# A Mamba-2 block and a ternary FFN on eight cores: no warming products on TensorE, and the small parameter table loaded behind the first half batch of x

## The chip, the cores and the metric

The kernel runs on the 8 cores of one Trainium2 chip. Each core computes two of the sixteen sequences and needs nothing of the others. The metric is the device time of one execution in microseconds, which is that of the slowest core.

## What is computed

x has 16 sequences of 512 rows of 256 numbers. Two residual layers are applied, each between layer norms:

```python
x = x + layernorm(u + mamba2(u))        # u = layernorm(x)
x = x + layernorm(ffn(layernorm(x)))

# mamba2, per sequence
z, xBC, dt = split(u @ in_proj_w.T)                 # 512, 768, 8 columns
xBC = silu(causal_conv4(xBC, conv_w) + conv_b)
dt = softplus(dt + dt_bias); dA = exp(-exp(A_log) * dt)
S_t = dA_t * S_(t-1) + (dt_t x_t) B_t ;  y_t = S_t C_t + D x_t
y = rmsnorm(y * silu(z)) * norm_w ;  return y @ out_proj_w.T

# ffn, with both weights made ternary (-1, 0, 1) against the mean of |w|
return gelu(u2 @ T(W1).T + b1) @ T(W2).T + b2
```

## The kernel before

Rows of x are handled in tiles of 128. A half batch is two tiles (256 rows), so a core has four of them, n = 0 to 3, each with a load of its own (`x_ld[n]`). Every matrix operand is split into a high and a low part (uTh and uTl for u, wx_hi and wx_lo for the projection weights), and the products of the parts are summed.

For each half batch the start goes like this: VectorE takes statistics of x ("ln1": st, mv, ve, L714 to L721), GpSimd raises the variance to the power -1/2 ("ln1 pow": rs, L544), VectorE forms u ("u", L732), TensorE transposes it into the bank pT with four instructions ("uT", L1228), ScalarE copies pT to uTh ("uT hi", L1058), and VectorE takes the rest as uTl ("uT lo", L738). ScalarE then casts the projection weights ("w hi": wx_hi, L1039, first of three), and TensorE starts the projections before the convolution ("conv in", bank pC, L1265).

The small parameters (convolution taps and biases, biases of the FFN, norm weights, selectors, dt_bias, A_log, D) lie in one table of 128 x 77 numbers, `cols` in memory and `colp` on the chip, called the columns here. One load brings it (38.5 KB). ScalarE issues it (L1017) as its first instruction; all other loads are issued by SP, in the order x(0), x(1), the two parts of wx, wz, wdt, x(2), x(3), w1, wout, w2, b2. The first reader of the columns is "a log" (a_pos, L1048), an exponential of A_log on ScalarE. It stands ahead of the first "w hi".

"warm" is a product of a tile of ones with itself, 256 columns wide, into the bank pE (L1466), which nothing reads. There are six: five before the first transposes, one between the first and the second four transposes. The first step of the softplus chain on VectorE that writes to pE waits for all six (`dve.wait_ge(warm_ps, WARMS)`).

The order of all steps is the hand-written table ORDER. Each engine walks it from the start and issues the steps that it has a part in, so each engine's queue is the table with the other engines' steps left out. An engine works through its queue strictly in order; waits between engines are semaphores.

Of the kernel before, what the change touches and what calls it, by code (L numbers as in the profile page):

```python
# [12 lines left out]
P = 128  # L13
# [15 lines left out]
D_MODEL = 256  # L29
D_STATE = 128  # L30
SP_STEPS = 15
WARMS = 6

ORDER = [
# [5 lines left out]
    ("wdt hi", 0), ("store", 2), ("add inter", 4), ("tap0", 1), ("add inter", 0), ("tap1", 0), ("tap1", 1),  # L43
# [4 lines left out]
    ("softplus", 4), ("softplus", 5), ("softplus exp", 0), ("silu", 0), ("silu", 1), ("tap0", 6), ("tap1", 6),  # L48
    ("dt in", 0), ("silu", 2), ("z silu", 0), ("tap1", 7), ("tap0", 7), ("softplus", 6), ("store", 3),
    ("softplus", 7), ("silu", 3), ("softplus", 8), ("z silu", 1), ("sum exps", 0), ("log dt", 0), ("store", 5),  # L50
    ("conv in", 6), ("uT", 2), ("z silu", 2), ("dt", 0), ("abs sum", 1), ("z silu", 3), ("conv in", 7),
    ("x token", 0), ("softplus", 9), ("inter decay", 4), ("silu", 4), ("silu", 5), ("diff lhs", 0),
# [65 lines left out]
def build(nc, x, w_dt, w_x, w_z, w_out, w1, w2, cols, b2, out):  # L118
# [29 lines left out]
    with ExitStack() as ctx:  # L148
        def sb(name, shape, dt=F32):
            return ctx.enter_context(nc.sbuf_tensor(name, shape, dt))  # L150

        def bank(name):
            return ctx.enter_context(nc.psum_tensor(name, [P, 512], F32))

        def sem(name):
            return ctx.enter_context(nc.semaphore(name))
# [9 lines left out]
        ones = sb("ones", [P, P])  # L166
# [11 lines left out]
        wdt = sb("wdt", [P, KM, P], F32R)  # L178
# [26 lines left out]
        u = sb("u", [P, T, DM])  # L205
# [77 lines left out]
        pE = bank("pE")  # L283
# [5 lines left out]
        x_ld = [sem(f"x_ld{n}") for n in range(UN)]  # L289
# [4 lines left out]
        ones_set = sem("ones_set")  # L294
# [34 lines left out]
        dtT_ps = sem("dtT_ps")  # L329
        dtT_ready = sem("dtT_ready")  # L330
        dt_ps = sem("dt_ps")
        warm_ps = sem("warm_ps")
        sp_step = sem("sp_step")
        sp_abs = sem("sp_abs")
        sp_exp = sem("sp_exp")
# [80 lines left out]
        def run(parts):  # L416
            for name, n in ORDER:
                if name in parts:
                    parts[name](n)

        def after_last_user(eng, users, step):

            before = None
            for name, n in ORDER:
                if (name, n) == step:
                    break
                if name in users and users[name](n):
                    before = users[name](n)
            if before:
                eng.wait_ge(*before)  # L430
# [16 lines left out]
        def states(t):  # L447

            return t - t // TB
# [21 lines left out]
        def r(j):  # L471
# [8 lines left out]
        pE_users = {"dt in": lambda b: (dtT_ready, b + 1), "diff": lambda i: (exp_half, i + 1),  # L480
                    "state": lambda t: (s_ready, states(t) + 1) if t % TB < TB - 1 else None}
# [4 lines left out]
        @block.sync  # L486
        def _(sy):
            def load(dst, src, done):
                sy.dma_start(dst, src).then_inc(done, 16)

            def load_x(n):
                load(X[:, J * n:J * n + J, :], xv[n // 2, n % 2], x_ld[n])

            load_x(0)
            load_x(1)
            load(wx_f[:, 0:3], w_x[:, 0:3], w_ld["wx0"])
            load(wx_f[:, 3:6], w_x[:, 3:6], w_ld["wx1"])
            load(wz_f[:], w_z, w_ld["wz"])
            load(wdt_f[:], w_dt, w_ld["wdt"])
            load_x(2)  # L500
            load_x(3)
            load(w1_f[:], w1, w_ld["w1"])
            load(wout_f[:], w_out, w_ld["wout"])
            load(w2_f[:], w2, w_ld["w2"])
            for row in (0, 32):
                load(b2f[row:row + 1], b2, w_ld["b2"])

            def store(t):
                sy.wait_ge(ob_ready, t + 1)
                sy.dma_start(ov[t // TB, t % TB], ob[t % OUTS]).then_inc(out_st[t % OUTS], 16)  # L510

            run({"store": store})
            for j in range(OUTS):
                sy.wait_ge(out_st[j], 16 * T // OUTS)
# [3 lines left out]
        def _(pool):  # L518
# [48 lines left out]
            def wdt_low(_):  # L567

                pool.wait_ge(wdt_hi, 1)
                nc.gpsimd.tensor_tensor(wdt[:, :, NH:2 * NH], wdt_f[:], wdt[:, :, 0:NH].bitcast(F32),  # L570
                                        ALU.subtract).then_inc(wdt_ready, 1)
# [136 lines left out]
        def _(dve):  # L708
# [51 lines left out]
            def softplus(n):  # L760

                v, a, e, d, z, qq, pp = (sp[:, i] for i in (0, 1, 2, 3, 4, 5, 6))
                rc, zs, p, ds = (sps[:, i] for i in range(4))
                dt_ps_v = pG[:, 0:T * 2 * NH].rearrange("p (t a h) -> p t a h", t=T, a=2)
                if n:
                    dve.wait_ge(sp_step, n)
                if n == 0:
                    dve.wait_ge(dt_ps, B)
                    dve.wait_ge(w_ld["cols"], 16)
                    op = nc.vector.tensor_tensor(rc, dt_ps_v[:, :, 0, :],  # L770
                                                 colp[:, DTB].unsqueeze(1).to_broadcast([P, T, NH]), ALU.add)
                elif n == 1:
                    dve.wait_ge(warm_ps, WARMS)
                    op = nc.vector.tensor_tensor(v, dt_ps_v[:, :, 1, :], rc, ALU.add)
                elif n == 2:
                    dve.wait_ge(sp_exp, 1)
                    op = nc.vector.tensor_scalar(d, e, 2.0, None, ALU.add)
                elif n == 3:
                    op = nc.vector.reciprocal(rc, d)
                elif n == 4:  # L780
                    op = nc.vector.tensor_tensor(z, e, rc, ALU.mult)
                elif n == 5:
                    op = nc.vector.tensor_copy(zs, z)
                elif n == 6:
                    op = nc.vector.tensor_tensor(qq, z, zs, ALU.mult)
                elif n == 7:
                    op = nc.vector.tensor_scalar(p, qq, 1.0 / 11, None, ALU.mult)
                elif n < 12:
                    op = nc.vector.scalar_tensor_tensor(p, p, 1.0 / (25 - 2 * n), qq, ALU.add, ALU.mult)
                elif n == 12:  # L790
                    op = nc.vector.scalar_tensor_tensor(pp, p, 1.0, z, ALU.add, ALU.mult)
                elif n == 13:
                    op = nc.vector.tensor_scalar(ds, v, 0.0, None, ALU.max)
                else:
                    op = nc.vector.scalar_tensor_tensor(dts, pp, 2.0, ds, ALU.mult, ALU.add)
                op.then_inc(sp_step, 1)
# [217 lines left out]

        @block.scalar
        def _(act):
            act.dma_start(colp[:], cols).then_inc(w_ld["cols"], 16)  # L1017

            loaded = [None]
# [206 lines left out]
        def _(pe):  # L1226
# [108 lines left out]
                                 start=True, stop=True).then_inc(diff_ps, 1)  # L1335

            def abs_sums(n):
                pe.wait_ge(absum_ready[n], 1)
                after_last_user(pe, pT_users, ("abs sums", n))
                nc.tensor.matmul(pT[:, 0:1], ones[:], absum[:, n:n + 1], start=True, stop=True).then_inc(absum_ps[n], 1)  # L1340
# [117 lines left out]
                        last.then_inc(down_first, 1)  # L1458
                last.then_inc(down_ps, 1)

            def warm(n):

                pe.wait_ge(ones_set, 1)
                after_last_user(pe, pE_users, ("warm", n))
                wide = ones[:].unsqueeze(1).to_broadcast([P, 2, P])
                nc.tensor.matmul(pE[:, 0:2 * P].rearrange("p (a t) -> p a t", a=2), ones[:], wide,  # L1466
                                 start=True, stop=True).then_inc(warm_ps, 1)

            run({"warm": warm, "uT": uT, "dt in": dt_in, "dt": dt, "conv in": conv_step, "z": z, "sums": sums, "head sums": head_sums,
                 "diff": diff, "abs sums": abs_sums, "xT": x_tok, "B and G": b_and_g, "inter": inter,  # L1470
                 "intra": intra, "state": state, "gateT": gateT, "project": project, "u2T": u2T, "up": up,
                 "down": down})
# [43 lines left out]
```

## Time and profile before

| what | us |
|---|---|
| median of 3 runs | 149.23 (149.15 to 149.67) |
| the profiled execution | 149.64 |
| its span, slowest core | 147.8 |
| spans of the 8 cores | 145.5 to 147.8 |
| busy on the slowest core: PE, DVE, ACT, POOL | 128.1, 117.4, 106.2, 97.5 |
| loads and stores of one core | 6.27 MB |

PE is TensorE, PEld its loading of weights, DVE VectorE, ACT ScalarE, POOL GpSimd; SPq and ACTq are the DMA issues of SP and ScalarE. The times of a row count from the start of the span. The granted clock is a share of TensorE's full speed: 1.00 is 2.4 GHz, 0.50 is 1.2 GHz. A float32 product takes two instructions in the profile.

### The profile page before, as it was taken

The page shows a single profiled execution, that of the slowest core. Times are in us where ns is not written, and L with a number is a line of the kernel's source. Part 1 is how long each engine was busy: PE and PEld are TensorE (multiplying, and loading weights), DVE is VectorE, ACT ScalarE, POOL GpSimd, SP SyncE. Part 2 cuts the span into 40 slices and gives each one's busy share as a digit, 9 for nine tenths or more (in the row PEclk, how much of TensorE's full clock was granted, in tenths as well). Part 3 has the DMA queues.
Part 4 walks back from the last instruction along what each step waited for, and adds up shares of the span by engine and source line. Part 5 has one row for each costly group of instructions (what it writes and reads, how often), then busy time and mean ns, then how long its engine had stood idle before and what let it go on. Part 6 is the DMA issues. An engine that isn't in the chain of part 4 may idle for free.

```text
span 147.8 us, 2987 instructions; the slowest of 8 cores (145.5 to 147.8 us)
## 1 busy us (share of the span) xinstructions
PE 128.1 (87%) x949; PEld 103.5 (70%) x949; DVE 117.4 (79%) x256; ACT 106.2 (72%) x201; POOL 97.5 (66%) x129
## 2 busy tenths in 40 slices
PE   7459999577979999999998989999999999998830
PEld 5238875364857765776874767799799998887820
DVE  0385796899947989999989999999998699464952
ACT  3048699996999899999977467673929947937500
POOL 7327699694197489499969966897875947605010
PEclk9955999987999999999999999999999999999995
DMA  3999920000000000000000000000000100200202
GB/s 97 213 274 340 320 118 0 0 7 2 0 0 2 0 4 0 0 0 4 0 0 0 7 2 4 0 0 0 4 0 0 51 25 2 71 0 2 75 1 71
DMA packets 3411, 6.27 MB, mean 42 GB/s; under 512 B 578, under 2 KB 2628, under 8 KB 3140
## 3 DMA queue, kind: packets, MB, share of 16 engines
q1 hardware_dynamic: 3252, 6.04, 13.4%
q8 instruction: 8, 0.13, 0.4%
q10 hardware_dynamic: 144, 0.04, 0.2%
q14 instruction: 7, 0.06, 0.1%
HBM read 5.03 MB, written 1.05 MB: 41 GB/s over the span
## 4 chain that ended last, share of the span: by engine, by line
PE 45%; issue 16%; ACT 14%; DVE 13%; POOL 4%; DMA 3%; DVEq 1%; POOLq 1%; ACTq 0%
PE pT L1228 6%; PE pZ L1403 6%; PE pC L1425 5%; PE pC L1454 5%; PE pZ L1300 5%; PE pY L1377 4%; DMA X<-x 3%; ACT L1024 3%; PE pC L1265 3%; DVE acc L755 3%; PE pE L1334 3%; ACT sz L1090 2%; PE pG L1365 2%; DVE ve L721 2%; PE pE L1386 2%
## 5 line engine op out<-in xcount | busy, mean ns | idle before, releaser
L1207 ACT ACTIVATE w_f<-pC,colp 128x256 f32<-128x256 f32 x32 | 13.2, 473 | 8.7 <-PE pC L1425 8.0
L755 DVE SCALAR_TENSOR_TENSOR acc<-pC,colp,acc 128x510 f32<-128x510 f32 (+2 forms) x24 | 16.5, 738 | 0.9 <-ACT xbc L1079 0.5
L1425 PE MATMUL pC<-wz_hi,w_t 128*128 128x256 f32 x64 | 16.4, 294 | 0.3 <-ACT w_f L1207 0.2
L1425 PE MATMUL pC<-wz_lo,w_t 128*128 128x256 f32 x64 | 15.7, 282 | 0.0
L1454 PE MATMUL pC<-w_t,uTh 128*128 128x256 f32 x56 | 14.3, 292 | 0.3 <-DVE uTl L971 0.3
L1454 PE MATMUL pC<-w_t,uTl 128*128 128x256 f32 x56 | 13.5, 278 | 0.0
L1425 PEld LDWEIGHTS pC<-wz_hi,w_t 128*128 128x128 f32 x64 | 12.1, 190 | 1.6 <-issue 0.9
L1024 ACT ACT_TABLE_LOAD x10 | 12.8, 1283 | 0.2
L601 POOL TENSOR_TENSOR acc<-acc,xbc 128x511 f32<-128x511 f32 x10 | 12.6, 1282 | 0.0
L544 POOL TENSOR_TENSOR rsf<-vef,mhalf 128x2 f32<-128x2 f32 x4 | 3.0, 751 | 14.5 <-DVE vef L721 14.5
L1265 PE MATMUL pC<-uTh,wx_hi 128*128 128x512 f32 (+1 forms) x28 | 10.8, 392 | 1.9 <-DVE acc L755 1.8
L1425 PEld LDWEIGHTS pC<-wz_lo,w_t 128*128 128x128 f32 x64 | 12.2, 191 | 0.0
L544 POOL TENSOR_TENSOR rs<-ve,mhalf 128x2 f32<-128x2 f32 x8 | 6.9, 868 | 7.5 <-DVE ve L721 7.3
L1135 ACT ACTIVATE R<-pE 128x512 f32<-128x512 f32 x16 | 9.6, 599 | 2.9 <-PE pE L1334 2.5
L1377 PEld LDWEIGHTS pY<-xtok,R 128*64 128x64 f32 x256 | 8.1, 138 | 4.2 <-DVE R L878 2.3
L1454 PEld LDWEIGHTS pC<-w_t,uTh 128*128 128x128 f32 x56 | 10.5, 188 | 0.8 <-DVE uTl L971 0.5
L625 POOL TENSOR_TENSOR drhs<-c_rhs,colp 64x512 fp32r<-64x512 f32 x8 | 9.9, 1249 | 1.6 <-DVE c_lhs L826 1.0
L878 DVE SCALAR_TENSOR_TENSOR R<-R,bg 128x1024 f32<-128x1024 f32 x8 | 10.9, 1363 | 0.0
L1454 PEld LDWEIGHTS pC<-w_t,uTl 128*128 128x128 f32 x56 | 10.5, 188 | 0.1
L971 DVE TENSOR_TENSOR uTl<-w_f,uTh 128x512 fp32r<-128x512 f32 x10 | 7.9, 787 | 3.0 <-ACT uTh L1216 2.9
L1265 PE MATMUL pC<-uTl,wx_hi 128*128 128x512 f32 (+1 forms) x28 | 10.2, 371 | 0.0
L1377 PE MATMUL pY<-xtok,R 128*64 128x64 f32 x256 | 9.2, 225 | 0.6 <-DVE wz_f L895 0.6
(196 smaller groups left out, 435.8 us busy)
## 6 DMA issues: line engine op xcount, KB each, us to landing
w_f<-w SPq DMA_DIRECT2D x2, 1024.0 KB, 13.6
X<-x SPq DMA_DIRECT2D x4, 256.0 KB, 6.8
out<-acc SPq DMA_DIRECT2D x8, 128.0 KB, 1.8
wx_f<-w_x SPq DMA_DIRECT2D x2, 384.0 KB, 6.9
wz_f<-w_z SPq DMA_DIRECT2D x1, 512.0 KB, 8.7
wout_f<-w_out SPq DMA_DIRECT2D x1, 512.0 KB, 13.1
colp<-cols ACTq DMA_DIRECT2D x1, 38.5 KB, 4.4
b2f<-b SPq DMA_DIRECT2D x2, 1.0 KB
```

Of the source, the lines that this page charges most:

```text
L544: nc.gpsimd.tensor_tensor(rs[:, J * n:J * n + J], ve[:, J * n:J * n + J], mhalf[:], ALU.pow).then_inc(done, 1)
L601: nc.gpsimd.tensor_tensor(acc[q % RING][:, 1:L], acc[q % RING][:, 1:L], xbc[q // CH][:, q % CH, 1:L], ALU.add).then_inc(tap1_added, 1)
L625: nc.gpsimd.tensor_tensor(drhs[0:HALF_ROWS, heads], c_rhs[:, g].bitcast(F32).unsqueeze(1).to_broadcast([HALF_ROWS, NH // 2, P]), hsel.unsq ...
L755: nc.vector.scalar_tensor_tensor(acc[q % RING][:, tap:L], conv_bank(q)[:, 0:L - tap], colp[:, w:w + 1], acc[q % RING][:, tap:L], ALU.mult, ...
L878: nc.vector.scalar_tensor_tensor(Rt, Rt, F32_MAX, bg[t % J][:, 1, :].unsqueeze(1).to_broadcast([P, NH, P]), ALU.min, ALU.mult).then_inc(mi ...
L1024: nc.scalar.preload_act_table_set(table)
L1135: nc.scalar.activation(R[:, t % TB, 4 * k:4 * k + 4, :], pE[:].rearrange("p (h t) -> p h t", h=4), ACT.Exp).then_inc(exp_half, 1)
L1207: nc.scalar.activation(hf[q % 2][:, c, :], pF[q % 2][:, c * HALF:(c + 1) * HALF], ACT.Gelu, bias=colp[:, m:m + 1]).then_inc(gelu_ready, 1)
L1265: nc.tensor.matmul(conv_bank(q)[:, half], wx_hi[:, m, c, :], part[:, c, cols], start=first, stop=False)
L1377: last = nc.tensor.matmul(pY[half, cols], R[:, t % TB, h, half], xtok[t % XTOKS][:, cols], start=True, stop=True)
L1425: last = nc.tensor.matmul(pF[q % 2][:, c2 * HALF:(c2 + 1) * HALF], w1_t[:, c, m * P:(m + 1) * P], part[n % 2][:, c, :], start=(c, k) == (0 ...
L1454: last = nc.tensor.matmul(f_out(n, j), part[:, c, j * P:(j + 1) * P], w2_t[:, c, :], start=False, stop=(c, j) in last_of_bank and part is hl)
```

## The change

The six "warm" steps are taken out of ORDER, with their function, their semaphore and VectorE's wait for it; all other steps keep their order. "abs sums", which also reads the tile of ones, now waits for it itself. ScalarE waits for the first half batch of x before it issues the load of the columns.

```diff
-WARMS = 6
 ORDER = [
-    ("add tap1", 11), ("warm", 0), ("ln1", 0), ("x state", 7), ("uT hi", 0), ("store", 1), ("warm", 1), ("tap1", 10),
...
+    ("add tap1", 11), ("ln1", 0), ("x state", 7), ("uT hi", 0), ("store", 1), ("tap1", 10), ("u", 0), ("a log", 0),
...
                 elif n == 1:
-                    dve.wait_ge(warm_ps, WARMS)
                     op = nc.vector.tensor_tensor(v, dt_ps_v[:, :, 1, :], rc, ALU.add)
...
         def _(act):
+            act.wait_ge(x_ld[0], 16)
             act.dma_start(colp[:], cols).then_inc(w_ld["cols"], 16)
...
             def abs_sums(n):
+                pe.wait_ge(ones_set, 1)
                 pe.wait_ge(absum_ready[n], 1)
...
-            def warm(n):
-
-                pe.wait_ge(ones_set, 1)
-                after_last_user(pe, pE_users, ("warm", n))
-                wide = ones[:].unsqueeze(1).to_broadcast([P, 2, P])
-                nc.tensor.matmul(pE[:, 0:2 * P].rearrange("p (a t) -> p a t", a=2), ones[:], wide,
-                                 start=True, stop=True).then_inc(warm_ps, 1)
```

TensorE's queue from its start, before (line numbers of the kernel before; in brackets the semaphores that an instruction waits for):

```order
L1466 MATMUL pE<-ones 128x256 [waits ones_set] x5
L1228 MATMUL pT<-ident,u 128x128 [waits u_ready,ident_set]
L1228 MATMUL pT<-ident,u 128x128
L1228 MATMUL pT<-ident,u 128x128 [waits u_ready]
L1228 MATMUL pT<-ident,u 128x128
L1466 MATMUL pE<-ones 128x256 [waits ones_set]
L1228 MATMUL pT<-ident,u 128x128 [waits u_ready,uTl_ready]
```

and after (its line numbers are three smaller here):

```order
L1225 MATMUL pT<-ident,u 128x128 [waits u_ready,ident_set]
L1225 MATMUL pT<-ident,u 128x128
L1225 MATMUL pT<-ident,u 128x128 [waits u_ready]
L1225 MATMUL pT<-ident,u 128x128
L1225 MATMUL pT<-ident,u 128x128 [waits u_ready,uTl_ready]
```

The first transposes are now TensorE's first work, and the second four follow them with nothing between.

ScalarE's queue from its start, before:

```order
L1017 DMA colp<-cols 128x77
L1058 ACT_TABLE_LOAD
L1058 CAST uTh<-pT 128x2x256 [waits uT_ps]
L1024 ACT_TABLE_LOAD
L1048 ACTIVATE a_pos<-colp 128x16 [waits cols_ld]
L1039 CAST wx_hi<-wx_f 128x768 [waits wx0_ld]
```

and after:

```order
L1014 DMA colp<-cols 128x77 [waits x_ld0]
L1055 ACT_TABLE_LOAD
L1055 CAST uTh<-pT 128x2x256 [waits uT_ps]
L1021 ACT_TABLE_LOAD
L1045 ACTIVATE a_pos<-colp 128x16 [waits cols_ld]
```

The instructions stand in the same order; the load of the columns has a wait for x(0) ahead of it, and everything else of ScalarE is queued behind that wait.

## Rows read from the trace of the kernel before

**Rows 1.** The list of cores: span and mean granted clock of TensorE.

```profile
core 0: 146.4 us, clock 0.972
...
core 4: 147.8 us, clock 0.954
...
core 7: 147.0 us, clock 0.976
```

**Rows 2.** Timeline of core 4: start us, duration us, instruction [idle before <-released by].

```profile
0.80 0.44 ACTq L1017 DMA_DIRECT2D colp<-cols  x1
...
1.05 4.18 PE L1466 MATMUL pE<-ones 128*128 128x256 f32 x10 [1.05 <-POOL ones L519]
...
1.27 1.28 ACT L1058 ACT_TABLE_LOAD   x1 [1.27 <-PEq L1509]
...
5.40 0.75 DVE L714 BATCH_NORM_STATS2 st<-X 128x6 f32<-128x256 f32 x2 [5.40 <-DMA X<-x]
...
8.15 1.09 PE L1228 MATMUL pT<-ident,u 128*128 128x128 f32 x4 [2.91 <-DVE u L732]
...
9.03 1.06 PE L1466 MATMUL pE<-ones 128*128 128x256 f32 x2
...
9.27 0.59 ACT L1058 CAST uTh<-pT 128x512 fp32r<-128x512 f32 x1 [6.71 <-PE pT L1228]
...
11.05 1.09 PE L1228 MATMUL pT<-ident,u 128*128 128x128 f32 x4 [0.96 <-DVE u L732]
11.17 0.21 ACT L1048 ACTIVATE a_pos<-colp 128x16 f32<-128x16 f32 x1
11.29 0.81 ACT L1039 CAST wx_hi<-wx_f 128x768 fp32r<-128x768 f32 x1
...
12.25 0.55 PE L1265 MATMUL pC<-uTh,wx_hi 128*128 128x256 f32 x1
```

**Rows 3.** Timeline of core 0 (first two rows) and of core 7 (last four).

```profile
4.80 0.75 DVE L714 BATCH_NORM_STATS2 st<-X 128x6 f32<-128x256 f32 x2 [4.80 <-DMA X<-x]
...
7.54 0.67 PE L1228 MATMUL pT<-ident,u 128*128 128x128 f32 x4 [2.16 <-DVE u L732]
...
4.49 0.75 DVE L714 BATCH_NORM_STATS2 st<-X 128x6 f32<-128x256 f32 x2 [4.49 <-DMA X<-x]
...
7.23 1.09 PE L1228 MATMUL pT<-ident,u 128*128 128x128 f32 x4 [1.54 <-DVE u L732]
...
13.55 0.75 DVE L714 BATCH_NORM_STATS2 st<-X 128x6 f32<-128x256 f32 x2 [0.99 <-DMA X<-x]
...
16.86 0.41 DVE L732 TENSOR_SCALAR u<-X,mv,rs 128x256 f32<-128x256 f32 x1 [0.76 <-POOL rs L544]
```

**Rows 4.** TensorE by stretches, core 4 (three), core 0 (last): from:to, length, busy, clock, DMA share, GB/s.

```profile
8.00:9.00 1.00, 0.85 (x4) 0.53 0.98 278
...
12.00:13.00 1.00, 0.88 (x4) 0.50 1.09 324
...
30.00:60.00 30.00, 27.22 (x144) 0.94 0.01 2
...
30.00:60.00 30.00, 27.65 (x154) 1.00 0.01 2
```

**Rows 5.** DMA, core 4: q10 in 0:12; both queues in 2.5:3; packets in 6:7; issues, us to landing.

```profile
q10 hardware_dynamic: 144, 0.04, 2.9%
...
q10 hardware_dynamic: 60, 0.02, 42.3%
q1 hardware_dynamic: 57, 0.06, 32.8%
...
DMA packets 93, 0.25 MB, mean 246 GB/s; under 512 B 13, under 2 KB 13, under 8 KB 93
...
colp<-cols ACTq DMA_DIRECT2D x1, 38.5 KB, 4.4
...
wdt_f<-w_dt SPq DMA_DIRECT2D x1, 8.0 KB, 8.5
```

More of the change, by code:

```diff
@@ L31 @@
 SP_STEPS = 15
-WARMS = 6
 ORDER = [
[5 rows of a table removed]
-    ("wdt hi", 0), ("store", 2), ("add inter", 4), ("tap0", 1), ("add inter", 0), ("tap1", 0), ("tap1", 1),
[4 rows of a table removed]
-    ("softplus", 4), ("softplus", 5), ("softplus exp", 0), ("silu", 0), ("silu", 1), ("tap0", 6), ("tap1", 6),
-    ("dt in", 0), ("silu", 2), ("z silu", 0), ("tap1", 7), ("tap0", 7), ("softplus", 6), ("store", 3),
[4 rows of a table added]
+    ("uT lo", 2), ("conv in", 0), ("wdt hi", 0), ("store", 2), ("add inter", 4), ("tap0", 1), ("add inter", 0),
[4 rows of a table added]
+    ("conv in", 5), ("softplus", 4), ("softplus", 5), ("softplus exp", 0), ("silu", 0), ("silu", 1), ("tap0", 6),
+    ("tap1", 6), ("dt in", 0), ("silu", 2), ("z silu", 0), ("tap1", 7), ("tap0", 7), ("softplus", 6), ("store", 3),
     ("softplus", 7), ("silu", 3), ("softplus", 8), ("z silu", 1), ("sum exps", 0), ("log dt", 0), ("store", 5),
@@ L331, in build @@
         dt_ps = sem("dt_ps")
-        warm_ps = sem("warm_ps")
         sp_step = sem("sp_step")
@@ L1459, in down @@
                 last.then_inc(down_ps, 1)
-            def warm(n):
-                pe.wait_ge(ones_set, 1)
-                after_last_user(pe, pE_users, ("warm", n))
-                wide = ones[:].unsqueeze(1).to_broadcast([P, 2, P])
-                nc.tensor.matmul(pE[:, 0:2 * P].rearrange("p (a t) -> p a t", a=2), ones[:], wide,
-                                 start=True, stop=True).then_inc(warm_ps, 1)
-            run({"warm": warm, "uT": uT, "dt in": dt_in, "dt": dt, "conv in": conv_step, "z": z, "sums": sums, "head sums": head_sums,
+            run({"uT": uT, "dt in": dt_in, "dt": dt, "conv in": conv_step, "z": z, "sums": sums, "head sums": head_sums,
                  "diff": diff, "abs sums": abs_sums, "xT": x_tok, "B and G": b_and_g, "inter": inter,
```

15 rows, old and new, of the table ORDER are left out of this document.

## The prediction

> **What bounds the kernel now.** I read the list of cores first. The time is that of the slowest core: cores 4 and 7 take 147.8 and 147.0 us, core 0 takes 146.4 [rows 1]. The profiled run took 149.64 us around a span of 147.8, so 1.84 us lie outside the span; the median of the runs shown is 149.23.
>
> Then the start, in order of time, on core 4 [rows 2]. VectorE's row of statistics (st) is its first; it can do nothing until the first half batch of x is there, at 5.40 us. From there one chain runs without a hole: statistics, u, four transposes on TensorE (8.15, 1.09 us), the copy uTh on ScalarE (9.27), a table load that needs no data, a_pos at 11.17 (the first reader of the columns, L1048), the first weight cast wx_hi (11.29, 0.81 us), and the first projection product pC at 12.25, released by that cast. TensorE's ten warming instructions (five products, two instructions each) run from 1.05 to 5.23, before the chain has begun; the sixth product (9.03, 1.06 us) stands in a hole that lasts until the next transposes at 11.05.
>
> Does the start set the end? Span minus VectorE's first start is 142.4 us on core 4 (147.8 - 5.40) and 142.5 on core 7 (147.0 - 4.49), though their x came 0.91 us apart [rows 1 to 3]. On core 0 it is 141.6 (146.4 - 4.80); what it lacks is a fall of the clock between 30 and 60 us, where core 4 has a mean granted clock of 0.94 and core 0 has 1.00 [rows 4]. So a core with that fall ends some 142.4 us after its x, and the slowest core is one that has the fall and a late x.
>
> **The change part by part.**
>
> *The five early products.* They are beside an idle TensorE: nobody waits for their output, and the transposes at 8.15 wait for u. Their time on the path is 0. The two waits that go or come with them (VectorE no longer waits for the products in the softplus chain, TensorE waits for the ones before the sums of |w|) are on things done early and asked for much later (the last of them, the sixth product, is done at 10.09): 0.
>
> *The sixth product.* 1.06 us from 9.03, done by 10.09, before transposes that cannot start until 11.05 [rows 2]. Price 0; without it the hole is just empty.
>
> *The clock that they buy.* This is the one thing that warming could give. On core 0 the four transposes took 0.67 us, on cores 4 and 7 they took 1.09 [rows 2, 3]; core 4's granted clock between 8 and 9 us is 0.53, so it worked at 1.2 GHz, and that 2.9 us after the last early product (5.23 to 8.15) [rows 4]. Warming saves 0.42 us on a core like 0, and nothing on the two cores that end last. Without it every core pays 1.09. Core 0 then ends 0.42 later at most, at 146.8, still 1.0 before core 4. I take 0 for the slowest core; the bounds are 0 and +0.42. In the first projection products core 4 is granted 0.50 (12 to 13 us) although it was warmed, so there is no full clock there for the removal to lose [rows 4].
>
> The Trainium skill ("TensorE: Matmul & The Clock Gate", section "HAM oscillation — how this bites in real kernels") tells of bursts of products parted by waits, where the engine is throttled again in each wait and the next burst starts cold. By that rule the early products are lost in the wait for u and the sum keeps its 0; by the opposite it would have +0.42. Core 4 agrees with it and core 0 does not.
>
> *The columns leave the way of x.* Before, ScalarE issues them at 0.80, ahead of all its work [rows 2]. Between 2.5 and 3.0 us the columns' queue (q10) moved 60 packets while the queue of x (q1) moved 57 [rows 5]: they take turns. All 144 packets of the columns took 2.9% of 16 engines' 12 us, which is 0.35 us on each engine. If instead each packet counts alike, whatever its size, 144 packets at the pace of 60 + 57 in 0.5 us are 0.62 us. The lower bound is 0: x may wait on its slowest engine for something else. I take 0.35, since it is the measured time of just these packets; x is then there at about 5.05 on core 4.
>
> *The columns' own wait.* ScalarE's first instruction now waits for x. Queued behind it are the columns' issue (0.44 us), the first table load (1.28), and uTh. 5.05 + 0.44 + 1.28 = 6.8, and uTh cannot start before 9.27 - 0.35 = 8.9, so 2.1 us of cover are left: 0. TensorE, VectorE and GpSimd wait for nothing of this stretch earlier.
>
> *When the columns land.* This is where it can cost. a_pos needs them at 11.17 - 0.35 = 10.8; behind it on ScalarE stands the cast wx_hi, which the first projection product waits for, so a late column moves everything one for one. Before, they took 4.4 us from issue to landing [rows 5]. From 5.05 that is 9.45, 1.35 us in time. They now meet the weights instead of x: between 6 and 7 us 93 packets with 0.25 MB moved; taking turns with them, 144 packets take 144/93 = 1.5 us, against 144/120 = 1.2 us at the 60 in half a microsecond of before. So I expect some 4.4 + 0.3 us, still a microsecond in time, and price it 0. The far bound is the small load wdt_f: 8 KB, but 8.5 us to land behind the others [rows 5]. The columns would come at 13.55, and 2.75 us late.
>
> The Trainium skill ("DMA: Bandwidth & Descriptors", section "Queues, rings and completion order") says that each DMA engine alternates between the queues that have work, packet by packet. By it the columns don't stand behind SP's whole list and the sum stays as it is; by one common line the term would be the +2.75 above. The 60 packets beside 57 agree with it.
>
> *Does the 0.35 pass through?* The third part of x is the next thing that could hold it: its landing is not moved, since the same bytes are ahead of it. Core 7 already waited 0.99 us for it at 13.55, yet VectorE had 0.76 us of idle time left before the next u at 16.86, which GpSimd's rs released [rows 3]. And core 7 ends no later after its x than core 4 does (142.5 and 142.4). That room is more than 0.35, so the gain passes.
>
> Sum: 0 + 0 + 0 - 0.35 + 0 + 0 = -0.35 us. The profiled run would be 149.64 - 0.35 = 149.29; against the median, 149.23 - 0.35 = 148.9.
>
> **The rivals.**
>
> *The columns come late (slower).* The place is a_pos on ScalarE, at about 10.8 us; it decides once the columns take more than 10.8 - 5.05 = 5.8 us from x's landing. Against it: 4.4 us before, in company, and the turns taken. For it: all weights are in the queues by then, and 8.5 us for wdt_f. At the far bound the time is 148.9 + 2.75 = 151.6; half way, 150.3. Chance 0.10.
>
> *The warming did serve the slowest core.* If on it the transposes, or the rise afterwards, hung on those products, the price is the 0.42 between core 0 and the others: 148.9 + 0.42 = 149.3. For it: core 0. Against: cores 4 and 7. Chance 0.17. The Trainium skill ("TensorE: Matmul & The Clock Gate", section "Part 1: The HAM clock gate") has the clock go up only after sustained work, by which this rival would hold wherever x is early enough to find the clock still up; core 0 shows that, core 4 the contrary.
>
> *x does not come earlier.* It is bound by its own packets, and the columns only fill gaps. Then nothing changes: 149.2. Between 2.5 and 3.0 the two queues kept the engines busy for 42.3 + 32.8 = 75% of the time, so there were gaps [rows 5]. Chance 0.14.
>
> *x comes earlier by far more.* Core 4 gets x 0.91 us after core 7. If that lateness is due to the columns, whose turn comes on a slow engine as often as anywhere, all of it goes: 149.2 - 0.9 = 148.3. Chance 0.12.
>
> **How the numbers follow.** Forecast 148.9 us, chance 0.47, between 148.6 (by the 0.62) and 149.1. The range for 8 in 10 reaches from 148.3 to 149.9, so it leaves out nearly all of the late columns and a little of the greatest gain. About 0.5%, or 0.75 us, is what a measurement of this kernel can tell from no change. Faster by more than that means under 148.5: the large gain and the edge of the forecast, 0.15. Slower means over 150.0: late columns, 0.12. Within: 0.73.
>
> **What would show it.** VectorE's first start on the cores earlier by about 0.35; transposes of 1.09 us on all eight cores; a_pos straight behind the table load, with no idle time put down to the columns; span minus first start still near 142.4 on the last core. I am wrong if ScalarE idles before a_pos, if x's start has not moved, or if the last core's rise of the clock comes later against its first projection product than core 4's did.

## The result and the profile after

The changed kernel takes **151.24 us** (median of 4 runs, 150.79 to 151.88), the kernel before 149.37 us in the 4 runs beside it (149.15 to 149.67). The ratio is 1.0127, with a 95% interval of 1.0083 to 1.0171: slower by more than 0.5%. The forecast was 148.9 us, with a range up to 149.9.

The profiled run took 151.44 us around a span of 149.6; before it was 149.64 around 147.8. So 1.8 us have to be found inside the span. The list of cores after, the same columns as [rows 1]:

```profile
core 0: 148.3 us, clock 0.988
core 1: 149.6 us, clock 0.985
core 2: 148.2 us, clock 0.994
core 3: 148.0 us, clock 0.996
core 4: 148.9 us, clock 0.986
```

All eight are longer (the other three 148.0 to 148.8). The mean clocks are higher than in [rows 1], but they can't be set against each other: for core 1 the view of stretches gives 1.00 even where the transposes take 1.09 us, their length at a granted 0.53 on core 4 before [rows 2, 4]. From 4 to 8 us (busy times of PE, PEld, DVE, ACT, POOL, then clock, DMA share, GB/s):

```profile
4.00:8.00 4.00, 1.09 (x4) 0.71 (x4) 2.66 (x12) 1.75 (x2) 1.16 (x4) 1.00 0.79 178
```

So nothing is concluded from these means; at the start, the clock is better read from the length of the products. The timeline of core 1, the slowest, answers to [rows 2]:

```profile
3.67 0.75 DVE L711 BATCH_NORM_STATS2 st<-X 128x6 f32<-128x256 f32 x2 [3.67 <-DMA X<-x]
...
3.67 0.43 ACTq L1014 DMA_DIRECT2D colp<-cols  x1
4.13 1.28 ACT L1055 ACT_TABLE_LOAD   x1 [4.13 <-DMA X<-x]
7.53 0.59 ACT L1055 CAST uTh<-pT 128x512 fp32r<-128x512 f32 x1 [2.12 <-PE pT L1225]
8.14 1.28 ACT L1021 ACT_TABLE_LOAD   x1
13.55 0.21 ACT L1045 ACTIVATE a_pos<-colp 128x16 f32<-128x16 f32 x1 [4.13 <-DMA colp<-cols]
13.68 0.81 ACT L1036 CAST wx_hi<-wx_f 128x768 fp32r<-128x768 f32 x1
...
6.41 1.09 PE L1225 MATMUL pT<-ident,u 128*128 128x128 f32 x4 [6.41 <-DVE u L729]
9.31 1.09 PE L1225 MATMUL pT<-ident,u 128*128 128x128 f32 x4 [1.81 <-DVE u L729]
14.63 0.55 PE L1262 MATMUL pC<-uTh,wx_hi 128*128 128x256 f32 x1 [4.24 <-ACT wx_hi L1036]
```

Three things are to be seen. VectorE starts at 3.67 us, where the eight cores before started between 4.49 and 5.40. ScalarE's table load and uTh come as forecast: ScalarE then waits for TensorE's transposes, not the other way round. And at 9.42 us ScalarE asks for the columns and stands still for 4.13 us until they land. Behind a_pos stands the cast wx_hi, so TensorE's first projection product waits too (4.24 us) and starts at 14.63, which is 2.38 us later than the 12.25 of core 4 in [rows 2].

The list of waits of core 1 from 8 to 15 us says who stands behind whom (in all, times, longest), and the page's chain of work gives the columns 7% of the span:

```profile
POOL wx_lo L578 <- ACT wx_hi L1036: 6.0, 1, 6.0
...
PE pC L1262 <- ACT wx_hi L1036: 4.2, 1, 4.2
ACT a_pos L1045 <- DMA colp<-cols: 4.1, 1, 4.1
```

When do the columns move? Core 1's DMA view for 3 to 8 us, then 8 to 9, then 9 to 10 (packets, MB, share of the 16 engines; q10 is the columns' queue, as in [rows 5]):

```profile
q1 hardware_dynamic: 551, 1.02, 91.2%
...
q1 hardware_dynamic: 110, 0.30, 97.2%
q10 hardware_dynamic: 21, 0.01, 2.6%
...
q1 hardware_dynamic: 198, 0.27, 81.4%
q10 hardware_dynamic: 67, 0.02, 7.8%
```

And the page's line on the columns' issue (last number: us to landing):

```profile
colp<-cols ACTq DMA_DIRECT2D x1, 38.5 KB, 9.9
```

They were issued at 3.67. From 3 to 8 us queue q1 moves 551 packets and q10 not one; on none of the eight cores does q10 move a packet before 8.5 us. They land 9.9 us after their issue, where it took 3.5 to 4.4 us on the eight cores before.

To see what the start does to the end I worked out, from the timelines and the lists of cores of all runs, the mean over the eight cores of four numbers: VectorE's first start, the idle time before a_pos that is put down to the columns, the start of the first projection product, and the span (us):

```
                                 first st   a_pos waits   first pC    span   span - pC
before                             4.98        0           11.62     146.8     135.1
after                              3.84        2.76        13.43     148.6     135.1
e1  no warming products            4.54        0           11.39     146.7     135.3
e2  columns wait for x             3.90        2.54        13.02     148.2     135.2
e6  SyncE holds the weights too    3.92        1.9         12.67     147.9     135.2
e10 columns behind wz (SyncE)      3.95        1.78        12.56     147.6     135.1
e7  columns at 2.43 us             3.87        0.61        11.33     146.5     135.2
e9  columns at 1.80 us (SyncE)     4.04        0           10.88     145.5     134.6
e5  columns at 1.74, no warming    3.82        0           10.67     145.9     135.2
e4  columns at 1.74, warming kept  3.81        0           10.41     145.2     134.8
```

(e3 and e8, of experiment 5, have 135.7 and 135.6; there VectorE waits up to 2.2 us for the third x.) The last column hardly moves: **whatever the start of the first projection product is, the kernel ends some 135 us later**. Before to after, that start moved by +1.81 us and the span by +1.8.

### The profile page after: what moved, and what is told of

Its sections match the earlier page's. It is cut to its first block, busy times and chain, and to the rows that moved or that the text cites. A ratio compares the mean times of both kernels' runs of the same rounds, so it can differ in the third digit from the quotient of the medians.

```text
span 149.6 us, 2962 instructions; the slowest of 8 cores (148.0 to 149.6 us)
## 1 busy us (share of the span) xinstructions
PE 122.5 (82%) x937; PEld 99.7 (67%) x937; DVE 117.6 (79%) x256; ACT 106.0 (71%) x201; POOL 98.1 (66%) x129
## 4 chain that ended last, share of the span: by engine, by line
PE 41%; issue 17%; ACT 14%; DVE 10%; DMA 8%; POOL 6%; DVEq 1%; POOLq 1%; ACTq 0%
DMA colp<-cols 7%; PE pZ L1401 6%; PE pC L1423 5%; PE pC L1452 5%; PE pT L1225 4%; PE pZ L1297 4%; PE pY L1375 4%; ACT L1021 3%; DVE acc L752 3%; POOL wx_lo L578 2%; ACT sz L1087 2%; PE pG L1363 2%; PE pE L1331 2%; PE pC L1262 2%; DMA X<-x 2%
## 5 line engine op out<-in xcount | busy, mean ns | idle before, releaser
L1452 PE MATMUL pC<-w_t,uTl 128*128 128x256 f32 x56 | 13.5, 278 | 0.0
L1423 PEld LDWEIGHTS pC<-wz_hi,w_t 128*128 128x128 f32 x64 | 12.2, 190 | 1.6 <-issue 0.9
L598 POOL TENSOR_TENSOR acc<-acc,xbc 128x511 f32<-128x511 f32 x10 | 12.6, 1285 | 0.1
L1423 PEld LDWEIGHTS pC<-wz_lo,w_t 128*128 128x128 f32 x64 | 12.2, 191 | 0.0
L1262 PEld LDWEIGHTS pC<-uTh,wx_hi 128*128 128x128 f32 x28 | 6.5, 232 | 7.4 <-issue 6.8
L1452 PEld LDWEIGHTS pC<-w_t,uTh 128*128 128x128 f32 x56 | 10.5, 188 | 0.8 <-DVE uTl L967 0.5
L874 DVE SCALAR_TENSOR_TENSOR R<-R,bg 128x1024 f32<-128x1024 f32 x8 | 10.9, 1368 | 0.0
L1262 PE MATMUL pC<-uTl,wx_hi 128*128 128x512 f32 (+1 forms) x28 | 10.7, 384 | 0.0
L1452 PEld LDWEIGHTS pC<-w_t,uTl 128*128 128x128 f32 x56 | 10.5, 188 | 0.1
L1225 PE MATMUL pT<-ident,u 128*128 128x128 f32 x16 | 3.4, 354 | 8.3 <-DVE u L729 8.2
## 6 DMA issues: line engine op xcount, KB each, us to landing
colp<-cols ACTq DMA_DIRECT2D x1, 38.5 KB, 9.9
```

The costliest lines, as they stand in the source:

```text
L598: nc.gpsimd.tensor_tensor(acc[q % RING][:, 1:L], acc[q % RING][:, 1:L], xbc[q // CH][:, q % CH, 1:L], ALU.add).then_inc(tap1_added, 1)
L874: nc.vector.scalar_tensor_tensor(Rt, Rt, F32_MAX, bg[t % J][:, 1, :].unsqueeze(1).to_broadcast([P, NH, P]), ALU.min, ALU.mult).then_inc(mi ...
L1262: nc.tensor.matmul(conv_bank(q)[:, half], wx_hi[:, m, c, :], part[:, c, cols], start=first, stop=False)
L1423: last = nc.tensor.matmul(pF[q % 2][:, c2 * HALF:(c2 + 1) * HALF], w1_t[:, c, m * P:(m + 1) * P], part[n % 2][:, c, :], start=(c, k) == (0 ...
L1452: last = nc.tensor.matmul(f_out(n, j), part[:, c, j * P:(j + 1) * P], w2_t[:, c, :], start=False, stop=(c, j) in last_of_bank and part is hl)
```

## The experiments

**1 and 2. The two halves of the change, each alone.** e1 is the kernel after without ScalarE's wait: the warming products are gone, the columns are issued at 0.8 us as before.

```diff
         def _(act):
-            act.wait_ge(x_ld[0], 16)
             act.dma_start(colp[:], cols).then_inc(w_ld["cols"], 16)
```

> The changed kernel with the columns issued at once again, so this is the removal of the six warming products alone. Theory (the late columns are the whole loss, warming gives the slowest core nothing): within 0.5% of before, 149.0 to 149.8, VectorE's first start between 4.5 and 5.4 us as before, all first transposes 1.09 us, a_pos straight behind the table load. Rival (the loss comes from the missing warming): 151.0 or more.

Measured: 149.26 us against 149.15, ratio 1.001 (0.9988 to 1.0033). The eight cores' transposes take 1.08 or 1.09 us, and no a_pos waits. The warming products were worth nothing that this measurement can see.

e2 is the kernel before with ScalarE's wait added and the warming kept.

```diff
         def _(act):
+            act.wait_ge(x_ld[0], 16)
             act.dma_start(colp[:], cols).then_inc(w_ld["cols"], 16)
```

> The kernel before with the wait for x(0) ahead of the columns' issue and nothing else, so warming is kept. Theory (late columns): a_pos waits 1.8 to 4.1 us for the columns, which land 11.5 to 13.5 us into the span, and the time is that of the changed kernel, 150.8 to 151.9. Rival (missing warming): 148.0 to 149.4, since x is there over 1 us earlier.

Measured: ratio 1.0124 (1.0097 to 1.0151), the whole loss of the change (1.0127). Core 6 of e2:

```profile
3.57 0.75 DVE L714 BATCH_NORM_STATS2 st<-X 128x6 f32<-128x256 f32 x2 [3.57 <-DMA X<-x]
...
6.31 0.67 PE L1229 MATMUL pT<-ident,u 128*128 128x128 f32 x4 [0.62 <-DVE u L732]
...
13.27 0.55 PE L1266 MATMUL pC<-uTh,wx_hi 128*128 128x256 f32 x1 [3.50 <-ACT wx_hi L1040]
...
12.19 0.22 ACT L1049 ACTIVATE a_pos<-colp 128x16 f32<-128x16 f32 x1 [3.29 <-DMA colp<-cols]
```

x is early here too (3.48 to 4.17 us on the eight cores), so its gain comes from the columns' wait, not from the missing products. With the warming kept the transposes take 0.67 us on this core, and it helps nothing: a_pos is what is late. The columns land at 10.8 to 12.6 us and a_pos waits 1.6 to 3.3 us, both a little under what was expected; the time (151.08 us) is as expected. The loss is the wait for the columns; what the missing products add is within the interval of e1.

**3. Why are the columns late: the place in the order, or the late start of an idle queue?** In e10 SyncE issues them in its own row, which has been busy since 0.8 us, right behind wz; ScalarE waits for nothing.

```diff
             load(wz_f[:], w_z, w_ld["wz"])
+            load(colp[:], cols, w_ld["cols"])
             load(wdt_f[:], w_dt, w_ld["wdt"])
...
-            act.wait_ge(x_ld[0], 16)
-            act.dma_start(colp[:], cols).then_inc(w_ld["cols"], 16)
```

> The kernel after, but SyncE issues the columns in its own row right behind wz (about 3.2 us); ScalarE waits for nothing at its start. Theory (order of issue, not the queue or the idle ScalarE): the columns land with wz or just behind it, at 11.0 to 12.5 us, and a_pos waits 1.3 to 3 us, as when ScalarE issued them at that moment. Rival (a queue that starts late from nothing is slow by itself): in a queue that has run since 0.8 us they land before 10 us and a_pos waits less than 0.5 us.

Measured (150.29 us in the profiled run): a_pos waits on all eight cores, 1.17 to 3.27 us; the columns land 7.7 to 9.4 us after the issue, so at 10.9 to 12.7. SyncE's row on core 5:

```profile
2.77 0.43 SPq L486 DMA_DIRECT2D wz_f<-w_z  x1
3.24 0.43 SPq L486 DMA_DIRECT2D colp<-cols  x1
3.71 0.99 SPq L486 DMA_DIRECT2D wdt_f<-w_dt  x1
```

And the DMA view of core 5 for 3 to 4 us, its issues with KB and us to landing:

```profile
wz_f<-w_z SPq DMA_DIRECT2D x1, 512.0 KB, 7.7
colp<-cols SPq DMA_DIRECT2D x1, 38.5 KB, 7.7
wdt_f<-w_dt SPq DMA_DIRECT2D x1, 8.0 KB, 7.4
```

2.77 + 7.7, 3.24 + 7.7, 3.71 + 7.4: they land at 10.5, 10.9 and 11.1, in the order of their issue, half a megabyte and 8 KB alike. The rival of the idle queue falls.

In e7 the columns stay in ScalarE's queue, idle until then, but are issued at 2.43 us, behind both parts of wx and ahead of wz.

```diff
-            act.wait_ge(x_ld[0], 16)
+            act.wait_ge(consts, 6)
```

> The kernel after, but ScalarE waits for the sixth of GpSimd's constants (about 2.4 us) instead of for x: the columns are issued behind the two parts of wx and ahead of wz or beside it. Theory (order of issue): they land with the second part of wx, about 9.0 to 10.5 us, so a_pos waits 0 to 0.8 us; time 148.3 to 149.3 us, between the issue behind the identity and the kernel after. Rival (only an issue before x has landed matters, how long before doesn't): as with the issue behind the identity, a_pos without any wait on all cores, x as early as in the kernel after, 148.0 to 148.6 us.

Measured: 149.42 us, ratio 1.0015 (0.999 to 1.004), a little above the range that the order of issue gave. The columns land at 8.6 to 10.9 us (6.2 to 8.5 after the issue); four cores wait 0.72 to 1.58 us, four not at all. Core 5, the slowest:

```profile
11.54 0.55 PE L1262 MATMUL pC<-uTh,wx_hi 128*128 128x256 f32 x1 [1.25 <-ACT wx_hi L1036]
...
10.46 0.22 ACT L1045 ACTIVATE a_pos<-colp 128x16 f32<-128x16 f32 x1 [1.15 <-DMA colp<-cols]
```

The waits are up to twice the 0.8 us expected. The rival (any moment before x has landed will do) falls: 0.7 us between this issue and the next experiment's cost up to 1.6 us of waiting.

e6 is the kernel after in which SyncE waits for x too, before it issues wz and the rest.

```diff
             load(wx_f[:, 3:6], w_x[:, 3:6], w_ld["wx1"])
+            sy.wait_ge(x_ld[0], 16)
             load(wz_f[:], w_z, w_ld["wz"])
```

> The kernel after, but SyncE too waits for the first half batch of x before it issues wz, wdt_f and the rest: when the columns are issued at about 3.6 us only x and the two parts of wx stand ahead of them in all queues. Theory (transfers begin in order of issue over all queues, so the lateness is the bytes issued ahead): the columns land soon behind the second part of wx, at 9.0 to 10.3 us, a_pos waits 1 us at most instead of 2.0 to 4.1, and their own first packet moves before 7 us. Rival (a queue that starts from nothing needs its 8 to 10 us whatever is ahead): they land at 11.5 to 13.5 as before. Later weights come later by what they were held; the total time isn't what this run is for.

Measured (one run, 150.68 us): a_pos waits 1.1 to 2.6 us, the columns land at 11.1 to 12.0, and their first packets move after 7 us on every core, not before. That is earlier than in the kernel after (11.4 to 13.6), but what order of issue was said to give (9.0 to 10.3) is missed on all cores, and five of the eight lie in the rival's 11.5 to 13.5. SyncE's row on core 3 shows why: wz now goes out at the very moment of the columns (3.60 on this core; on every core wz is 0.00 to 0.01 us ahead).

```profile
3.59 0.33 SPq L486 DMA_DIRECT2D wz_f<-w_z  x1
3.96 0.43 SPq L486 DMA_DIRECT2D wdt_f<-w_dt  x1
```

So this run did not take wz out of the way, as I had meant; it put wz beside the columns, and the columns finish just about when wz does. Of two loads issued together, both move together, as x and the columns did before [rows 5]. It is e10 and e7 that carry the verdict; e6 by itself decides nothing.

The bytes account for it roughly. Ahead of the columns stand 0.51 MB of x in e9 (below), 1.28 MB with wx in e7, 1.79 MB with wz in e10; they land, in the mean of the eight cores, at 6.3, 9.9 and 11.4 us. The 0.77 MB of wx cost 3.6 us, some 210 GB/s, and the 0.51 MB of wz 1.6 us, some 320 GB/s. On core 1 of the kernel after the engines moved 205 GB/s from 3 to 8 us, 307 from 8 to 9 and 302 from 10 to 13. With wz counted as ahead, e6 has e10's 1.79 MB and a mean of 11.6. In the mean, then, the columns are about as late as the bytes issued ahead of them make them.

Two things this leaves open. The kernel after has a mean of 12.3, 0.9 us more than e10, with only the 8 KB of wdt certainly ahead in addition; the third x, issued at 3.71, within half a microsecond of the columns, may be the rest, but no run separates it. And the order says nothing of the spread between cores: in e7, where all issue at 2.43, the four cores with x at 3.47 to 3.60 us get the columns at 10.0 to 10.9, the four with x at 3.97 to 4.37 at 8.6 to 9.5. In e5 and in the kernel after it is the same, in e2 it is not. Why, no run shows.

**4. The same change with the columns out of x's way, but not late.** e5 is the kernel after, with ScalarE waiting for the identity matrix (GpSimd's, ready at 1.7 us) instead of for x.

```diff
-            act.wait_ge(x_ld[0], 16)
+            act.wait_ge(ident_set, 1)
```

> The kernel after, but ScalarE waits for the identity (GpSimd's, at about 1.7 us) instead of for x before it issues the columns; no warming products. Theory (the time of issue decides, warming is worth nothing): the columns land before a_pos asks, as with this issue and the warming kept; a_pos without idle time; transposes 1.09 us on all eight cores; the time is that of the version with warming, 148.0 to 148.8 us. Rival (warming is worth something once x is early enough to find the clock still up): 0.4 us or more over the version with warming, so 148.7 to 149.2 us.

Measured: **148.36 us, ratio 0.9954 (0.9932 to 0.9976)**. Core 1, one of the two slowest:

```profile
3.77 0.75 DVE L711 BATCH_NORM_STATS2 st<-X 128x6 f32<-128x256 f32 x2 [3.77 <-DMA X<-x]
...
10.61 0.55 PE L1262 MATMUL pC<-uTh,wx_hi 128*128 128x256 f32 x1
...
9.53 0.22 ACT L1045 ACTIVATE a_pos<-colp 128x16 f32<-128x16 f32 x1
```

x is as early as in the kernel after, a_pos stands straight behind the table load, and the first product comes 4.0 us earlier than on core 1 of the kernel after. The columns land at 5.0 to 8.7 us. The rival (warming worth 0.4 us or more, 148.7 to 149.2 us) is not borne out.

e4 is the kernel before with the same wait added, so with the warming products kept.

```diff
         def _(act):
+            act.wait_ge(ident_set, 1)
             act.dma_start(colp[:], cols).then_inc(w_ld["cols"], 16)
```

> The kernel before (with warming), in which ScalarE issues the columns after GpSimd's identity tile is set, at about 1.7 us: behind x(0) and x(1) and ahead of all weights. Theory 1 (transfers of the two queues are served by the order of their issue): x(0) lands at 3.5 to 4.1 us as in the changed kernel, the columns by 7 us, a_pos doesn't wait, 148.0 to 148.8. Theory 2 (the queues take turns whenever both have work, and the columns were late only since weights were being moved): x(0) lands later than 4.3 us on most cores, 148.8 to 149.5.

Measured: **148.29 us, ratio 0.9935 (0.9907 to 0.9964)**, the best of all runs. The columns land at 5.6 to 8.4 us, on six cores later than the 7 us expected, and still in time. On five of the eight cores the first transposes take 0.67 us, as on core 5:

```profile
6.70 0.67 PE L1229 MATMUL pT<-ident,u 128*128 128x128 f32 x4 [1.29 <-DVE u L732]
...
10.39 0.55 PE L1266 MATMUL pC<-uTh,wx_hi 128*128 128x256 f32 x1
```

In the profiles e4's first product is 0.26 us earlier in the mean than e5's (10.41 and 10.67). Between the two times (148.29 and 148.36) nothing can be told apart: their intervals overlap. On a core whose first transposes took 0.67 us, 6.4 us pass from VectorE's first start to the first product (core 5: 3.95 to 10.39), on the others 6.85 (core 6: 4.02 to 10.87), so the 0.42 us do reach the first product. What they are worth at the end, over five cores of eight, is too little for these runs: that stays open.

e9 puts the columns at the same place of the order in SyncE's row, at 1.80 us.

```diff
             load_x(1)
+            load(colp[:], cols, w_ld["cols"])
             load(wx_f[:, 0:3], w_x[:, 0:3], w_ld["wx0"])
...
-            act.wait_ge(x_ld[0], 16)
-            act.dma_start(colp[:], cols).then_inc(w_ld["cols"], 16)
```

> The kernel after, but SyncE issues the columns in its own row, between the first two loads of x and the two parts of wx (about 1.75 us); ScalarE waits for nothing at its start. Theory (the place in the order of issue decides, in whichever queue): the columns land by 8.5 us at the latest, a_pos waits on no core, x as early as in the kernel after; the weights and the third x come 0.5 us of issue later; time 148.0 to 148.9 us, as with ScalarE's issue at 1.74 us. Rival (a queue of its own was what let them by): they land behind x(1) but the whole of SyncE's row shifts and the third x holds VectorE longer, 149.0 us or more.

Measured: 148.34 us, ratio 0.9952 (0.9922 to 0.9982); landing at 5.9 to 7.2 us, no wait. The place in the order gives the result, in whichever queue.

**5. The other way out: don't let anything wait behind a_pos.** e3 is the kernel after with a_pos moved behind the casts wx_hi.

```diff
-    ("add tap1", 11), ("ln1", 0), ("x state", 7), ("uT hi", 0), ("store", 1), ("tap1", 10), ("u", 0), ("a log", 0),
+    ("add tap1", 11), ("ln1", 0), ("x state", 7), ("uT hi", 0), ("store", 1), ("tap1", 10), ("u", 0),
...
-    ("uT lo", 0), ("u", 1), ("uT lo", 1), ("store", 0), ("w hi", 1), ("w hi", 2), ("w lo", 0), ("w lo", 1), ("uT", 0),
+    ("uT lo", 0), ("u", 1), ("uT lo", 1), ("store", 0), ("w hi", 1), ("w hi", 2), ("a log", 0), ("w lo", 0), ("w lo", 1), ("uT", 0),
```

> The changed kernel with the step a log (a_pos and its table load) moved behind the third weight cast, so that no cast waits for the columns; they land just as late. Theory: the first projection product no longer waits for the columns but for wx_hi, at about 10.5 to 11 us in place of 12.5 to 14.6, and the time falls to 147.5 to 148.8: x's earlier landing shows at last. Rival (x's landing is not what sets the end, or the third part of x or the wdt load takes over): 149.2 or more.

Measured: 149.34 us, ratio 1.0012 (0.9993 to 1.003). The loss is gone, but the gain that I expected (147.5 to 148.8) did not come; the time is the rival's, though not for its reasons on six of the eight cores. On core 0, the second u takes 2.21 us for its two instructions, where they take 0.73 on core 5 of the same run:

```profile
9.16 2.21 DVE L729 TENSOR_SCALAR u<-X,mv,rs 128x256 f32<-128x256 f32 x2
...
9.33 1.90 POOL L578 TENSOR_TENSOR wx_lo<-wx_f,wx_hi 128x768 fp32r<-128x768 f32 x1 [0.32 <-ACT wx_hi L1036]
...
11.43 0.69 PE L1225 MATMUL pT<-ident,u 128*128 128x128 f32 x2 [1.06 <-DVE u L729]
11.77 0.56 PE L1262 MATMUL pC<-uTh,wx_hi 128*128 128x256 f32 x1
```

The cast came so early that GpSimd's wx_lo began at 9.33, between VectorE's two instructions, and the pair ended at 11.37, some 0.14 us after wx_lo. TensorE's last two transposes, ahead of the first product in its row, waited for it. Six cores showed this (0 to 4 and 7). On cores 5 and 6, where both had begun before wx_lo, the first product came at 10.08 and 9.96 instead of 11.24 to 11.82. The Trainium skill ("SBUF — State Buffer", section "SBUF: two separate sides") says that VectorE and GpSimd share a pair of ports, and that between a VectorE instruction in a two-port performance mode and one of GpSimd, whoever starts first holds the pair for its whole instruction while the other is blocked. This trace agrees, with 2.21 us against 0.73; in which mode u ran, no view of it says.

e8 adds to e3 that GpSimd's first wx_lo waits for the second u.

```diff
+                if n == 0:
+                    pool.wait_ge(u_ready, 2 * J)
```

> The kernel after with a_pos moved behind the casts wx_hi, and GpSimd's first wx_lo held until the second u is done. Theory (with a_pos moved alone, the gain went to GpSimd's wx_lo running beside VectorE's second u and tripling its time): u takes its 0.7 us again, the third x is the next thing waited for, and the time is 147.5 to 148.8 us. Rival (something else holds the start of the second stage, the third x or the weights): 149.0 to 149.5 us, as with a_pos moved alone, though u is short.

Measured: 148.67 us, ratio 0.9958 (0.9934 to 0.9983). Core 0:

```profile
9.90 0.73 DVE L731 TENSOR_SCALAR u<-X,mv,rs 128x256 f32<-128x256 f32 x2
14.54 0.75 DVE L713 BATCH_NORM_STATS2 st<-X 128x6 f32<-128x256 f32 x2 [1.65 <-DMA X<-x]
...
10.77 1.82 POOL L580 TENSOR_TENSOR wx_lo<-wx_f,wx_hi 128x768 fp32r<-128x768 f32 x1 [1.02 <-DVE u L731]
```

u is whole again and half a per cent comes back; next in line is the third x.

**6. The third x.** e11 is e4 with the third x ahead of wdt and wz in SyncE's row.

```diff
             load(wx_f[:, 3:6], w_x[:, 3:6], w_ld["wx1"])
+            load_x(2)
+            load(wdt_f[:], w_dt, w_ld["wdt"])
             load(wz_f[:], w_z, w_ld["wz"])
-            load(wdt_f[:], w_dt, w_ld["wdt"])
-            load_x(2)
```

> The kernel before with the columns issued behind the identity (as in the version that beat both), and in SyncE's row the third x ahead of wdt and wz. Theory (with the columns out of the way and in time, the next thing waited for is the third x, 0.3 to 1.8 us on VectorE): that wait goes, 147.6 to 148.3 us. Rival (wz is then late, and ScalarE's cast wz_hi waits for it instead): 148.3 to 149.3 us.

Measured: 148.60 us, ratio 0.9975 (0.9949 to 1.0001). The rival holds. Core 7:

```profile
13.23 1.05 ACT L1040 CAST wz_hi<-wz_f 128x1024 fp32r<-128x1024 f32 x1 [0.61 <-DMA wz_f<-w_z]
```

VectorE's wait for the third x is gone on seven cores, but wz_hi waits 0.61 to 2.96 us on all eight, and four wait 0.8 to 1.6 us for the fourth x. What is put ahead in the common order is paid by what then stands behind.

## Why the prediction was wrong

By its own steps:

- **The five early products and the sixth, 0: right, as far as e1 tells.** e1 leaves them out and has the columns as before: ratio 1.001 (0.9988 to 1.0033).
- **The clock that they buy, 0 with bounds to +0.42: fits, but is not settled.** All transposes after took 1.09 us, as forecast, and e1 shows no loss clear of noise. The rival that the warming served the slowest core had priced it at 0.42 us, or 0.28%; the interval of e1 ends at 1.0033, so that price lies within it, near its end: unlikely, not excluded.
- **The columns leave the way of x, -0.35: right in kind, a third of the size.** VectorE's first start went from 4.98 to 3.84 in the mean of the eight cores, so -1.14 (core 4, from 5.40 to 3.92: -1.48). The step took the share of the *mean* DMA engine; that x has to wait for the slowest of them would explain the rest, but no view here shows the engines one by one, so this is not shown. The rival "far earlier" (-0.91) was the better number. One caution: e1, with the columns at 0.8 us as before, has a mean of 4.54, so single profiles scatter by some 0.4 us here; the eleven runs with the columns issued later have means of 3.80 to 4.11.
- **ScalarE's own wait, 0: right.** Its table load ended at 5.41, uTh was asked of it at 7.53.
- **When the columns land, "4.4 + 0.3 us, still a microsecond in time, price 0": this is the step that failed.** They took 7.5 to 9.9 us, and a_pos waited 1.8 to 4.1 us on every core. The step read 60 packets beside 57 as a rule that queues take turns, whenever each was issued. But those two loads had been issued at the same moment. Issued 0.7 to 1.4 us behind wz, the columns moved nothing for over 4 us and landed when the loads issued around them did (on core 1 wz at 12.2, columns 13.6, wdt_f 13.7). The Trainium skill ("DMA: Bandwidth & Descriptors", section "Queues, rings and completion order") says that each engine alternates between the queues that have work; here 551 packets of q1 passed while the columns' were issued and not moving. If an issued load is work, measurement and page differ, and the measurement decides. I had leant on the page where a row, wdt_f with 8 KB and 8.5 us [rows 5], stood against it. What lies between issue and first packet (when an issued load becomes work for an engine) no view of these traces shows; the runs settle only that the place in the order of issue decides in the mean, not the queue.
- **The need for them** also moved: with x 1.1 us earlier, a_pos was asked at 9.4 on core 1, not at 10.8. The better the other step turned out, the worse this one had to. The far bound put the landing at 13.55, and core 1 measured just that; the rival "columns come late" named the place, the price and 150.3 to 151.6, and was given a chance of 0.10.
- **Passes through: right in kind.** Span minus first product is 135.1 before and after, so what reaches the first product reaches the end; in e5, x 1.16 us earlier made the span 0.9 us shorter in the mean. In the kernel after the gain never got that far. Span minus VectorE's first start was to stay near 142.4; it went to 145.9 on core 1 (149.6 - 3.67): the wait for the columns, 4.1 us, less the 0.6 of the sum below.
- **The signs of being wrong.** ScalarE idled before a_pos, which is the step above. The last sign came too: on core 4 before, the products of pC shrink from 0.41 to 0.28 us, so the clock rises, 2.7 us after the first of them (12.25), on core 1 after 4.3 us after it (14.63). Core 4, then core 1:

```profile
14.52 0.41 PE L1265 MATMUL pC<-uTh,wx_hi 128*128 128x256 f32 x1
14.93 0.28 PE L1265 MATMUL pC<-uTh,wx_hi 128*128 128x256 f32 x1
...
17.97 0.41 PE L1262 MATMUL pC<-uTl,wx_hi 128*128 128x256 f32 x1
18.97 0.28 PE L1262 MATMUL pC<-uTh,wx_hi 128*128 128x256 f32 x1
```

It cost the end nothing that can be seen, since core 1 then has no fall of the clock from 30 to 60 us (granted 1.00, core 4 before 0.94 [rows 4]).

The sum in place of mine, on the slowest cores: the first product came 2.38 us later (12.25 to 14.63); from there to the end core 4 before took 135.6 and core 1 after 135.0, with the later rise and the missing fall both in it. 2.4 - 0.6 = +1.8 us, which is the span's 149.6 - 147.8. e5 shows the forecast's own case: with the columns in time the ratio is 0.9954, so -0.7 us, where -0.35 was expected; x gained some 1.1 us there, not 0.35.

## What to carry to other kernels

In this kernel's start a load's landing time went by what was issued ahead of it over both queues, not by its own size or queue: 38.5 KB issued at 1.8 us landed at 6 to 7, at 3.3 us at 11 to 13. So before a load is moved back, count the bytes issued ahead of its new place, and compare it with the small load that already stands there; two loads that were issued at the same moment say nothing of it. To clear the way for the first load, move the other just behind it, not until it has landed; and don't keep an instruction that needs it in front of work that doesn't.

## What the runs showed that I had not expected

- The order of issue reaches over queues: a queue idle for 3.7 us waits behind another's backlog (7.5 to 9.9 us to landing), just as a load in the busy queue does (7.7 to 9.4).
- 38.5 KB beside the first load of x cost that load some 0.4 to 1.2 us (means of 4.54 in e1 and 4.98 before, against 3.80 to 4.11 in the eleven runs with the columns issued later).
- GpSimd's wx_lo (1.90 us) stops VectorE's u for its whole length when it starts first: 2.21 us instead of 0.73. An earlier cast thereby undid its own gain (e3 against e8: 1.0012 and 0.9958).
- In e5, e7 and the kernel after, the cores that got x earliest got the columns latest (e7: x at 3.60 us or before, columns at 10.0 or later; x at 3.97 or later, columns before 9.6). In e2 this was not so, and no run shows the reason.
- A microsecond of the start is a microsecond of the end in this kernel: the first projection product to the end took 134.6 to 135.3 us in the ten kernels of the table.
